# Key and query parts held twice in memory, and GpSimd's normalisation moved

### What does this kernel compute?

```python
q = (x @ Wq.T + bq).reshape(b, n, H, DK).transpose(0, 2, 1, 3)   # k and v likewise
logits = jnp.einsum('bhqd,bhkd->bhqk', q, k) / np.sqrt(DK)
logits = logits + jnp.log(jnp.clip(adj, 1e-8, None))[:, None, :, :]
attn = jax.nn.softmax(logits, axis=-1)
out = jnp.einsum('bhqk,bhkd->bhqd', attn, v).transpose(0, 2, 1, 3).reshape(b, n, d)
out = out @ Wo.T + bo
return _layer_norm(x + out, gamma, beta)
```

### Which lines change?

In memory the low and the high part of each key and query are now stored twice, by two stores in place of one, in the order in which the stacks want them (for the keys that order becomes high, high, low, low). A key load is one transfer in place of three, and a query load one in place of two. The counts in the waits follow. On GpSimd, layer_norm of the pair before moves ahead of the second widening and of the addition to x. The waits on first_stored of ScalarE and VectorE go from 16 * 8 to 16 * 16, and VectorE's on stored takes its counts from STORES in the same way as ScalarE's; those hunks are cut.

```diff
@@ -23,6 +23,8 @@
 TOK = N // HALVES
 TT = TOK // P
 OUTS = 6
+
+STORES = (0, 2, 4, 5)
 
 
 QT = 2
@@ -134,11 +135,11 @@
     adj_rows = adj.rearrange("b q k -> (b q) k")
     out_rows = out.rearrange("b t d -> (b t) d")
 
-    q_dram = nc.dram_tensor("q_parts", (2 * D, B * N), F32, kind="Internal").ap()
-    k_dram = nc.dram_tensor("k_parts", (2 * D, B * N), F32, kind="Internal").ap()
+    q_dram = nc.dram_tensor("q_parts", (4 * D, B * N), F32, kind="Internal").ap()
+    k_dram = nc.dram_tensor("k_parts", (4 * D, B * N), F32, kind="Internal").ap()
     v_dram = nc.dram_tensor("v_scratch", (B * N, D), F32, kind="Internal").ap()
-    q_store = q_dram.rearrange("(m l p) t -> p m l t", l=2, m=DC)
-    k_store = k_dram.rearrange("(m l p) t -> p m l t", l=2, m=DC)
+    q_store = q_dram.rearrange("(m r l p) t -> p m r l t", r=2, l=2, m=DC)
+    k_store = k_dram.rearrange("(m l r p) t -> p m l r t", r=2, l=2, m=DC)
 
     with ExitStack() as ctx:
         def sb(name, shape, dt=F32, scope=ctx):
@@ -290,28 +291,23 @@
             def load_k(heads, b):
 
                 first, count = 2 * heads, 2
-                rows = (k_dram[first // QH * 2 * P:(first // QH + 1) * 2 * P, b * N:(b + 1) * N]
+                rows = (k_dram[first // QH * 4 * P:(first // QH + 1) * 4 * P, b * N:(b + 1) * N]
                         .rearrange("(p h) t -> p h t", h=QH)[:, first % QH:first % QH + count, :])
-                stack = k_stack[:, first:first + count, :].bitcast(F32)
-                sp.dma_start(stack[0:QUARTER], rows).then_inc(k_loaded[heads], 16)
-                sp.dma_start(stack[QUARTER:QUARTER + DK], rows[DK:2 * DK]).then_inc(k_loaded[heads], 16)
-                sp.dma_start(stack[QUARTER + DK:P], rows[0:DK]).then_inc(k_loaded[heads], 16)
+                sp.dma_start(k_stack[:, first:first + count, :].bitcast(F32), rows).then_inc(k_loaded[heads], 16)
 
             def q_rows(quad, g):
-                return (q_dram[quad * 2 * P:(quad + 1) * 2 * P, g * PAIR:(g + 1) * PAIR]
+                return (q_dram[quad * 4 * P:(quad + 1) * 4 * P, g * PAIR:(g + 1) * PAIR]
                         .rearrange("(p h) t -> p h t", h=QH))
 
             def load_q_early(g):
 
-                for half in (slice(0, QUARTER), slice(QUARTER, P)):
-                    sp.dma_start(q_early[half, QH:EARLY, :].bitcast(F32),
-                                 q_rows(1, g)[:, 0:EARLY - QH, :]).then_inc(q_loaded[0], 16)
-                    sp.dma_start(q_early[half, 0:QH, :].bitcast(F32), q_rows(0, g)).then_inc(q_loaded[0], 16)
+                sp.dma_start(q_early[:, QH:EARLY, :].bitcast(F32),
+                             q_rows(1, g)[:, 0:EARLY - QH, :]).then_inc(q_loaded[0], 16)
+                sp.dma_start(q_early[:, 0:QH, :].bitcast(F32), q_rows(0, g)).then_inc(q_loaded[0], 16)
 
             def load_q_late(g):
 
-                for half in (slice(0, QUARTER), slice(QUARTER, P)):
-                    sp.dma_start(q_late[half].bitcast(F32), q_rows(1, g)[:, EARLY - QH:, :]).then_inc(q_loaded[1], 16)
+                sp.dma_start(q_late[:].bitcast(F32), q_rows(1, g)[:, EARLY - QH:, :]).then_inc(q_loaded[1], 16)
 
             def load_v(q, b):
 
@@ -336,31 +332,36 @@
                                  turned_probs[i * DK:(i + 1) * DK, gr].rearrange("p h k t r -> p (h k t r)")
                                  ).then_inc(regrouped, 16)
 
-            def store_first(dst, src, h, done):
+            def store_parts(o, m, tokens, parts, sem):
+
+                for r in range(2):
+                    dst = k_store[:, m, :, r, tokens] if o < 2 else q_store[:, m, r, :, tokens]
+                    sp.dma_start(dst, parts.bitcast(F32)).then_inc(sem, 16)
+
+            def store_first(o, src, h, done):
 
                 sp.wait_ge(proj_done, done)
                 for m in range(DC):
-                    sp.dma_start(dst[:, m, :, h * TOK:(h + 1) * TOK],
-                                 src[h][:, m].bitcast(F32)).then_inc(first_stored, 16)
+                    store_parts(o, m, slice(h * TOK, (h + 1) * TOK), src[h][:, m], first_stored)
 
             for n in range(ADJ_SLOTS):
                 load_adj(n)
 
             sp.wait_ge(x_lo_ready, 1)
             load_x(x_raw, 1, 0)
-            store_first(k_store, k_out, 0, 2)
-            store_first(q_store, q_out, 0, 4)
-            store_first(k_store, k_out, 1, 6)
-
-            sp.wait_ge(first_stored, 16 * 6)
+            store_first(0, k_out, 0, 2)
+            store_first(2, q_out, 0, 4)
+            store_first(0, k_out, 1, 6)
+
+            sp.wait_ge(first_stored, 16 * 12)
             load_k(2, 0)
             load_q_early(0)
             load_k(0, 0)
             load_k(1, 0)
-            store_first(q_store, q_out, 1, 8)
+            store_first(2, q_out, 1, 8)
             load_k(3, 0)
             load_q_late(0)
-            sp.wait_ge(first_stored, 16 * 8)
+            sp.wait_ge(first_stored, 16 * 16)
 
             def store_projection(g, b, i, n):
 
@@ -368,17 +369,16 @@
                 sp.wait_ge(proj_done, OUTS * (HALVES * (b + 1) + h) + o + 1)
                 token = (b + 1) * N + h * TOK
                 if o < 4:
-                    dst = (k_store if o < 2 else q_store)[:, o % DC, :, bass.ds(token, TOK)]
-                    src = proj_out[o % 2][:].bitcast(F32)
+                    store_parts(o, o % DC, bass.ds(token, TOK), proj_out[o % 2][:], stored[o % 2])
                 else:
-                    dst = v_dram[bass.ds(token + (o - 4) * 2 * P, 2 * P), :].rearrange("(k p) d -> p k d", p=P)
-                    src = proj_out[o % 2][:, 0, :].bitcast(F32).rearrange("p (k d) -> p k d", k=2)
-                sp.dma_start(dst, src).then_inc(stored[o % 2], 16)
+                    sp.dma_start(v_dram[bass.ds(token + (o - 4) * 2 * P, 2 * P), :].rearrange("(k p) d -> p k d", p=P),
+                                 proj_out[o % 2][:, 0, :].bitcast(F32).rearrange("p (k d) -> p k d", k=2)
+                                 ).then_inc(stored[o % 2], 16)
 
             def wait_stored(b, counts):
 
                 for buf in range(2):
-                    sp.wait_ge(stored[buf], 16 * (HALVES * 3 * b + counts[buf]))
+                    sp.wait_ge(stored[buf], 16 * (HALVES * STORES[-1] * b + counts[buf]))
 
             def attend(g, b, i, has_prev, has_cur, has_next, projecting):
                 if not has_cur:
@@ -405,7 +405,7 @@
                     store_projection(g, b, i, 0)
                 if last_of_batch and has_next:
 
-                    wait_stored(b, (5, 4))
+                    wait_stored(b, (STORES[-1] + STORES[2], STORES[-1] + STORES[1]))
 
                     sp.wait_ge(scores_ready, UNITS * g + 8)
                     load_k(0, b + 1)
@@ -520,13 +520,13 @@
                 queries = q_early[:, head] if head < EARLY else q_late[:, head - EARLY]
                 if j == 0:
 
-                    pe.wait_ge(q_loaded[0], 16 * 4 * (g + 1))
+                    pe.wait_ge(q_loaded[0], 16 * 2 * (g + 1))
                 if j in KEYS_FIRST:
 
-                    pe.wait_ge(k_loaded[KEYS_FIRST.index(j)], 16 * 3 * (b + 1))
+                    pe.wait_ge(k_loaded[KEYS_FIRST.index(j)], 16 * (b + 1))
                 if j == QUAD_FIRST[1]:
 
-                    pe.wait_ge(q_loaded[1], 16 * 2 * (g + 1))
+                    pe.wait_ge(q_loaded[1], 16 * (g + 1))
                 if not (first and j < 2):
 
                     pe.wait_ge(logits_ready, UNITS * g + j - 1)
@@ -758,7 +758,7 @@
                             if o < 4:
                                 if not (isinstance(b, int) and b == 0 and i == 0 and o < 2):
 
-                                    act.wait_ge(stored[o % 2], 16 * (3 * (HALVES * b + h) + o // 2))
+                                    act.wait_ge(stored[o % 2], 16 * (STORES[-1] * (HALVES * b + h) + STORES[o // 2]))
                                 high_part(proj_out[o % 2][:, 0, :], ring[bank_of(g, ("proj", n))][:, :],
                                           OUTS * (HALVES * (b + 1) + h) + o + 1, o)
                         use = ("ab"[half], j)
@@ -987,13 +987,13 @@
                     widen(g, 0)
                 if has_next:
                     clip(QT * (g + 1) + 1)
+                if has_prev:
+                    layer_norm(g - 1, g == 1)
                 if has_cur:
                     widen(g, 1)
                     pool.wait_ge(x_loaded, 16 * (g + 1))
                     nc.gpsimd.tensor_tensor(x_bo[:], x_bo[:], bo_row[:].unsqueeze(1).broadcast_to([P, QT, D]),
                                             ALU.add).then_inc(x_bo_ready, 1)
-                if has_prev:
-                    layer_norm(g - 1, g == 1)
 
             over_pairs(attend)
```

More of the change, by code:

```diff
@@ L43 @@
 GROUPS = P // DK
-QUARTER = P // 2
 ORDER = ((4, 0), (0, 0), (1, 0), (5, 0), (2, 0), (0, 1), (4, 1), (1, 1),
@@ L740, in attend @@
                         if j == 0 and not has_prev:
-                            act.wait_ge(first_stored, 16 * 8)
```

(5 more changed lines are left out.)

### What does the profiler show before the change?

The page is one execution under the profiler, slowest core; times in us unless marked ns, Lnnn a source line. Parts: engine busy times, 40 slices in busy tenths (PEclk is TensorE's granted clock), DMA queues, the critical chain, the costliest instruction groups (busy, mean ns, idle before and its releaser), DMA issues.

```text
span 1287.0 us, 25092 instructions
## 1 busy us (share of the span) xinstructions
PE 1130.6 (88%) x9344; PEld 811.6 (63%) x9344; DVE 986.9 (77%) x1716; ACT 1052.9 (82%) x1876; POOL 433.2 (34%) x359
## 2 busy tenths in 40 slices
PE   6599997999879997999979999899997999979895
PEld 5466664666656665676756666566665666656663
DVE  4588886887778876788867888678786787878883
ACT  3598886998878987888878898788887888879993
POOL 2023224443134441333432333433234432244434
PEclk9699998999989999999989999899998999989998
DMA  7865798566984679855698567876778756875543
GB/s 270 204 189 158 212 209 222 166 182 173 243 237 148 177 195 251 222 159 169 186 229 245 161 173 192 213 213 181 209 172 203 211 157 197 197 199 139 134 110 91
DMA packets 142775, 244.41 MB, mean 190 GB/s; under 512 B 17216, under 2 KB 89408, under 8 KB 142656
## 3 DMA queue, kind: packets, MB, share of 16 engines
q1 hardware_dynamic: 142656, 242.82, 70.3%
HBM read 126.36 MB, written 49.28 MB: 136 GB/s over the span
## 4 chain that ended last, share of the span: by engine, by line
PE 35%; DVE 22%; ACT 17%; DMA 9%; SPq 9%; issue 6%; POOL 1%; DVEq 0%; POOLq 0%; ACTq 0%
PE attn L592 12%; DVE neg_logits L833 12%; PE ring L563 11%; ACT neg_logits L714 8%; DMA probs_T<-turned_probs 8%; SPq L335 7%; PE score L534 6%; ACT probs_T L767 6%; DVE turned_probs L848 4%; DVE probs_T L900 3%; PE ring L611 2%; ACT proj_out L696 2%; PE ring L473 2%; PE ring L484 2%; DVE resid L872 1%
## 5 line engine op out<-in xcount | busy, mean ns | idle before, releaser
L833 DVE CUSTOM_DVE_ANT_0 neg_logits<-score,adj_log 128x1024 f32<-128x1024 f32 x512 | 617.4, 1212 | 121.8 <-PE score L534 121.8
L714 ACT ACTIVATE neg_logits<-neg_logits,neg_max 128x1024 f32<-128x1024 f32 x512 | 594.1, 1161 | 63.0 <-DVE neg_max L833 62.0
L563 PE MATMUL ring<-ident,neg_logits 128*128 128x128 f32 x3072 | 463.7, 282 | 61.9 <-DVE resid L872 33.4
L563 PEld LDWEIGHTS ring<-ident,neg_logits 128*128 128x128 f32 x3072 | 359.4, 143 | 212.0 <-issue 83.8
L767 ACT COPY probs_T<-ring 128x512 f32<-128x512 f32 x640 | 356.5, 588 | 90.4 <-PE ring L563 88.1
L534 PE MATMUL score<-k_stack,q_early 128*128 128x512 f32 x768 | 267.4, 437 | 68.1 <-DVE neg_max L833 52.6
L592 PE MATMUL attn<-probs_T,v_sb 128*32 128x256 f32 x4096 | 270.3, 395 | 0.3 <-ACT probs_T L767 0.3
L980 POOL COPY inv_wide<-inv_sum 128x256 f32<-128x256 f32 x64 | 25.4, 397 | 666.4 <-DVE inv_sum L855 666.4
L950 POOL TENSOR_SCALAR adj_log<-adj_log 128x1024 f32<-128x1024 f32 x64 | 178.2, 2786 | 141.0 <-DMA adj_log<-adj 141.0
L848 DVE STREAM_TRANSPOSE turned_probs<-neg_logits 128x1024 f32<-128x1024 f32 x128 | 158.8, 1240 | 48.0 <-DMA probs_T<-turned_probs 46.3
L534 PEld LDWEIGHTS score<-k_stack,q_early 128*128 128x128 f32 x768 | 123.9, 194 | 88.0 <-DVE neg_max L833 63.9
(11 more groups left out here) (59 smaller groups left out, 844.0 us busy)
## 6 DMA issues: line engine op xcount, KB each, us to landing
probs_T<-turned_probs SPq DMA_DIRECT2D x512, 128.0 KB, 4.3
adj_log<-adj SPq DMA_DIRECT2D x64, 512.0 KB, 6.4
k_stack<-k_parts SPq DMA_DIRECT2D x32, 512.0 KB, 9.1
k_stack<-k_parts SPq DMA_DIRECT2D x64, 256.0 KB, 9.8
q_early<-q_parts SPq DMA_DIRECT2D x64, 256.0 KB, 4.4
k_parts<-proj_out SPq DMA_DIRECT2D x28, 512.0 KB, 5.3
q_parts<-proj_out SPq DMA_DIRECT2D x28, 512.0 KB, 4.3
x_raw<-xT SPq DMA_DIRECT2D x16, 512.0 KB, 5.0
```

The costliest lines, as they stand in the source:

```text
L563: mm = nc.tensor.transpose(bank[:, k * P:(k + 1) * P], neg_logits[j % LSLOTS][:, kt * P:(kt + 1) * P], ident[:])
L714: nc.scalar.activation(neg_logits[j % LSLOTS][:], neg_logits[j % LSLOTS][:], ACT.Exp, bias=neg_max[j % LSLOTS][:], scale=-1.0, accum_out=r ...
L833: nc.vector.tensor_tensor_reduce(neg_logits[j % LSLOTS][:], score[j % 2][:], adj_log[(QT * g + t) % ADJ_SLOTS][:], -1.0, NEVER, ALU.add, A ...
```

### How long did it take before?

| | before |
|---|---|
| time, median of three (lowest to highest) | 1284.13 us (1281.88 to 1284.91) |
| profiled execution: its own time, span | 1288.78 us, 1287.0 us |
| busy share PE, ACT, DVE, POOL | 88%, 82%, 77%, 34% |
| moved by DMA | 244.41 MB, mean 190 GB/s |
| key loads: issues, size, median issue to landing | 32 of 512 KB, 9.1 us; 64 of 256 KB, 9.8 us |
| stores of key and query parts in the loop | 28 and 28 of 512 KB, 5.3 and 4.3 us |
| stores of key and query parts at the start | 4 and 4 of 512 KB, 5.0 and 9.6 us |
| before a batch end, 614 to 655 us | DMA engines 0.79 busy, 197 GB/s |
| after it, 655 to 692 us | DMA engines 0.89 busy, 235 GB/s |

### Did it help?

Run time went down by 2.6%.

The changed kernel takes 1249.76 us (1244.95 to 1255.18) against 1283.68 us in the same comparison: a ratio of 0.974, with an interval of 0.970 to 0.978. It is 34 us faster, where 12 us were forecast.

The account below looks back on a forecast made before the run. The prediction took arithmetic as the bound between batch ends and the chain of waits for the regroups at them. Terms of -18, +6, +3 and -3 us sum to -12 us, giving 1272 us, range 1246 to 1292 us.

Parts of the forecast that it names:

- A batch end holds what can be won: the first turn of the next pair waits for the last regroup.: At batch ends VectorE loses 46.3 us in eleven waits for the last regroup; about that much can be won.
- Four issues less on SyncE's queue send the regroups out 2.5 us earlier, seven times: -18 us.: At batch ends two query and two key issues, 0.58 to 0.61 us each plus gaps, leave the chain: -18 us.
- Wider transfers carry the same bytes, and nothing is counted for them.: Key loads ahead of the regroups cause some of the 11.47 us to landing; their widening was counted as nothing.
- It ends on the other side if the batch end is bound by bytes, not by issues.: Batch-end rival: earlier issue worth nothing, seven extra stores cost 2.7 us each, about 1306 us; chance of slower 0.21.
- The second copies cost 6 us at the batch ends and the start 3 us.: 512 KB more in each of 64 stores: a third of their time charged at batch ends, +6 us; start +3 us.
- The sum for the start: At the start, four more stores before the last wait ahead of the first key load, six fewer issues after: +3 us.
- The earlier normalisation only clears the extra store out of the way.: Normalisation on GpSimd ends sooner, so most of the extra store passes before the key loads; a third charged, +6 us.
- The widening of the inverse row sums, now later on GpSimd, still comes before PE asks for it.: The widening comes later, but PE asks for it only at step 4 of the next pair; no cost counted.
- -3 us after the last batch end, where the loads ahead of the regroups are shorter.: The last batch has shorter loads ahead of its regroups: -3 us.

### Why the prediction had the direction and missed the size

The main cause of the 34 us is the width of the key loads. At the end of a batch they stand in SyncE's queue ahead of the regroups, the 16 transfers that put the turned probabilities in place, and VectorE's next turn waits for the last of these. In the runs a load that fills all 128 partitions kept the DMA engines for a shorter time than the same bytes in transfers of 64 partitions, so the regroups behind it land sooner. With every load cut into two transfers of 64 partitions the changed kernel takes 1277.8 us; cut into as many transfers of 128 partitions it takes 1254.3 us; with the query loads alone cut to 64 partitions, 1253.7 us. The loads and the second copies without the move of the normalisation give 1252.1 us, of 1283.7 us before.

The second cause is the move of the normalisation, which relieves the same wait: with narrow loads and no second copies it brought 19.8 us alone, on top of the wide loads 2.3 us. So how much of the 34 us goes to either part depends on which is counted first; without the width 5.9 us of it are left, without the move 31.6 us. About half of the 23.5 us between the two cuts lies at the start of the kernel, where the width only pays back what the second copies cost.

- *A batch end holds what can be won: the first turn of the next pair waits for the last regroup.* Right. VectorE's wait for regroups fell from 46.3 to 14.2 us, and the profiled span by 38.4 us.
- *Four issues less on SyncE's queue send the regroups out 2.5 us earlier, seven times: -18 us.* Wrong. SyncE gained the slots, but the regroups need the pair's last turn, at step 9, and SyncE now waits there: 43.6 us in all, after 12.5 us before. From the start of that turn to the end of the last regroup's issue it took 12.15 us instead of 12.9 us at the batch end in the middle of the span, so the gain there was 0.75 us. In the timing, two transfers of full width for each load instead of one cost 4.6 us, with intervals that overlap.
- *Wider transfers carry the same bytes, and nothing is counted for them.* This is the step that failed most. Same bytes is not same time: while the first two key loads of a batch end were issued, each cut in two, the DMA engines moved 227 GB/s of their busy time with pieces of 64 partitions and 334 with pieces of 128. From the last regroup's issue to its landing it took 11.23 us on average over seven batch ends before and 7.72 us with the whole change. The width and the move both have a part in these 3.5 us: it was 7.68 us with wide loads and no move, 8.71 us with the move alone, and, with the whole change but each load cut in two, 9.42 us in pieces of 64 partitions and 7.95 us in pieces of 128. The Trainium skill, in "SBUF — State Buffer", section "Door 1: The DMA port swizzle", has a possible reason: partitions 0 to 63 reach only 8 of the 16 ports on the DMA side, no more than partitions 0 to 31 do. The order of the two rates above, 227 and 334 GB/s, agrees with that; no run here looks at ports.
- *It ends on the other side if the batch end is bound by bytes, not by issues.* Half right. The earlier issue was worth little (0.75 us at the batch end in the middle of the span, not 2.5 us), and the transfers decided. But what counted was not their bytes, which grew by 14%, but the time that they keep the DMA engines, and the wide loads cut that; the kernel became faster for that very reason.
- *The second copies cost 6 us at the batch ends and the start 3 us.* The batch ends were charged too much: with narrow loads, and the normalisation moved in both kernels, the copies cost 13.9 us in all, but from one batch end to the next nothing (152.7 us with them, 153.0 us without). They cost at the start, where the first key load waits for them in the same queue: it went out 8.5 us later, and the first batch end came 13.3 us later. The sum for the start also miscounted: twelve stores instead of six precede the last wait before the first key load, so six more and not four. Wide loads pay that back: with the whole change the first key load goes out at 34.2 us instead of 27.2 us, and yet the first batch end comes 2.5 us earlier than before.
- *The earlier normalisation only clears the extra store out of the way.* Too small. Moved alone, with no extra store, it brought 19.8 us, and VectorE's wait fell from 46.3 to 27.0 us. At all seven batch ends the ordinary query store now left 4.2 us ahead of the first key load instead of 0.6 us, and that load itself left 9.6 us ahead of the pair's last turn instead of 8.5 us, as SyncE was no longer held by its wait for the normalisation. Which of the two helped more was not tested. On top of wide loads it adds 2.3 us, which is within the spread of the runs. Both parts relieve one wait and can't be added.
- *The widening of the inverse row sums, now later on GpSimd, still comes before PE asks for it.* Right: no wait of PE for it appears in the trace after.
- *-3 us after the last batch end, where the loads ahead of the regroups are shorter.* About right in size: from the last regroup's landing at the last batch end to the end of the span it took 153.4 us before and 150.7 us after. No run shows whether the shorter loads are the reason.

### What carries over to other kernels?

When a chain ends in a transfer that sits long in the queue, look at what stands ahead of it and at how many partitions each of those transfers fills; a second copy in memory that lets one transfer fill all 128 partitions can pay even though it moves 14% more bytes. The Trainium skill, in "DMA: Bandwidth & Descriptors", section "Rules for kernel authors", advises one transfer of 128 partitions over two to disjoint halves. The runs agree: with one transfer for each load the kernel took 1249.8 us, with the pair of halves 1277.8 us. Two transfers of full width took 1254.3 us, so here the width counted for more than the number. Two repairs of one wait don't add: try each alone before either is credited with the gain.

### What was not expected of the hardware?

- While the first two key loads of a batch end were issued, the DMA engines moved 227 GB/s of their busy time when these came in pieces of 64 partitions and 334 GB/s when they came in pieces of 128, with as many pieces of the same size. At the start of the kernel, with the DMA engines 0.92 and 0.97 busy, it was 245 and 353 GB/s.
- A DMA share near 1 did not mean that the bytes were at their limit. The kernel before showed 1.06 at 242 GB/s between 640.2 and 649.8 us, and 0.93 at 217 GB/s from 25 to 55 us, where the changed kernel moved 351 GB/s at 0.95.

The rows give stretch and length, busy us (and instructions) of PE, its weight loads PEld, DVE, ACT and POOL, the granted TensorE clock, the DMA share and GB/s. First the kernel before, then the changed one:

```profile
640.20:649.80 9.60, 7.95 (x52) 6.53 (x51) 7.22 (x15) 7.09 (x13) 0.00 (x0) 1.00 1.06 242
...
25.00:55.00 30.00, 12.63 (x48) 9.13 (x48) 10.76 (x16) 7.35 (x12) 0.00 (x0) 0.60 0.93 217
```

```profile
25.00:55.00 30.00, 10.38 (x32) 6.97 (x30) 8.01 (x11) 6.20 (x9) 0.00 (x0) 0.60 0.95 351
```
